# A fetch one step ahead of its scaling, and block work spread over seven steps, in a four-layer graph kernel

## The chip, the cores and the metric

The kernel runs on one core of one Trainium2 chip. The metric is the device time of one execution in microseconds (us), the median of three runs. The profiled execution is a run of its own, with a span (first to last instruction) and a time of its own.

## The reference

A graph has 6250 nodes of 128 features and 206,250 edges (sorted by target), each with a source, a target, a type of 8, a type of 5 and a weight. Four layers of message passing follow one another:

```
h = x
for W in (W_in, W_hid, W_out):                 # layers 0, 1, 2: 8 relations
    t   = einsum('nd,rdo->rno', h, W)
    agg = segment_sum(t[type8, src] * weight, dst)
    h   = relu(agg)                            # layer 2: no relu
x = layernorm(x + h)
t     = einsum('ni,rio->rno', x, weight5)      # layer 3: 5 relations, gated
score = sigmoid((x @ gate_weight.T)[src, type5] + gate_bias[type5, 0])
agg   = segment_sum(score * t[type5, src], dst)
x = layernorm(x + relu(agg + bias))
```

All of it is float32.

## The kernel before

A first phase (some 950 us, not touched by the change) sorts the edges into cells and writes tables of where each edge's row is to be found. Then the four layers run, each over 17 **batches** of edges, and each batch in 16 **steps** (`u` = 0 to 15). The engines have one instruction stream each, written out by hand step by step (a function `body` for each engine), and semaphores between them; nothing is planned at run time. Batches 2 to 13 stand in loops of two batches a turn (`Fori(1, 7)`), the rest is written out.

In one step of a layer these things happen, each for another batch or position:

- **Fetch** (`gather` of TensorE, line 1587). VectorE compares a line of source numbers with the partition number (`find_src`, line 1209) and makes one-hot matrices `src_hot`; four matmuls with the resident node rows `h_even` or `h_odd` pick 4 x 128 rows into PSUM (two buffers). `fetched` (line 308) says which fetch a step issues: the one `LEAD` = 4 steps on, in the next batch.
- **Scale and write** (`keep_gather` of ScalarE, line 904; `write_rows` of SP, line 509). ScalarE scales the fetched rows by the edge's weight, or in layer 3 by its gate, into one of four buffers `g_out`, and SP writes them to `fetched_rows` in memory. In layer 3 VectorE first sums the gate of each row from the fetched gate columns (`gate_slots`, lines 1251 and 1256). All of this uses `fetched` too, so a step's scaling follows the fetch of the same step.
- **Sum tiles** (`sum_tiles`, line 1608). SP loads rows that were written a batch before back in edge order (line 520), VectorE makes `code_hot` (line 1219), and four matmuls sum into `acc`; ScalarE copies that to `acc_sb` (`keep_sums`, line 912). There is one `acc`: the next step's matmuls wait for the copy.
- **Spills** (`sum_spills`, line 1631). Edges that found no cell: GpSimd gathers their rows from a table in memory by indirect DMA (line 677, 40 a batch, at most 20 ahead), and five matmuls in two steps sum them in `window`; VectorE adds `window` to `sums` (`add_spill`, line 1271) at the start of each even step.
- **Weights** (`apply_weights`, line 1618). At steps 0, 4, 8 and 12, ahead of all else, TensorE multiplies four steps' `acc_sb` by the 8 (layer 3: 5) weight matrices, and VectorE adds the result to `sums` at 8 node positions (line 1278). The positions are loaded into registers with `first_nodes` (line 1261): eight at steps 0, 4, 8, 12, and one more at steps 2, 6, 10, 14 for the spill's add.
- **Block work.** A block is 98 nodes; 64 blocks. From batch 2 on, each step belongs to a block whose sums are complete: `quad_block(i - 2, u // 4)`, at stage `u % 4`, so four steps a block. What is left of the last four blocks runs after the layer's last step.

In layers 0 and 1 a block is a relu, one transpose back to node rows, and three products (384, 384 and 256 columns) with the next layer's weights; ScalarE keeps these in `rows_out` and stores them in the table that the next layer's spills read.

In layer 2 a block's four stages are the following. Transposes and products share one PSUM bank (`turn` and `product`).

- Stage 0: ScalarE copies the block's sums (`relu_block`, line 765); TensorE transposes them behind its tiles (`turn_block`, line 1445); VectorE adds the residual and takes mean and variance (lines 1181 to 1185); ScalarE takes the square root (`root_block`, line 815).
- Stage 1: VectorE's reciprocal and normalized rows `hrow` (lines 1188 and 1195).
- Stage 2: ScalarE issues the transfer of `hrow` to `h_odd` (`norm_block`, line 824); TensorE transposes it back (`turn_norm`, line 1457); VectorE clears the sums.
- Stage 3: ScalarE keeps the transpose as `h_t` (line 835); TensorE makes the first product (two relations and the five gate columns, 261 columns) ahead of its fetch; VectorE adds the gate bias (line 1201); ScalarE takes the sigmoid (line 793), writes the gates (795) and scales two relations' rows by them (798); TensorE makes the second product (384 columns) behind its tiles, ScalarE scales three more and issues the store (808).

In layer 3 a block has the same stages 0 to 2 without `turn_norm`, and a store of the output rows (line 828) in place of the transfer.

What a step's order is on each engine: TensorE takes the weights, `fin_middle`, the fetch, spills, tiles, `fin_end`. ScalarE takes `fin_middle`, the scaling, `fin_begin`, `keep_sums`, `fin_end`. VectorE takes the spill's add, `code_hot`, `src_hot`, the gate sums (layer 3), the spill's one-hot, the group adds (stages 0 and 1), and then the block's stage (`fin`, line 1165).

Of the kernel before, what the change touches and what calls it, by code (L numbers as in the profile page):

```python
# [42 lines left out]
LEAD, LATE = 4, 14  # L43
# [20 lines left out]
def gnn_program(nc, x, src, dst, type5, type8, edge_w, w_in, w_hid, w_out, w_gated, gate_w, gate_b, bias, out):  # L64
# [9 lines left out]
    with ExitStack() as ctx:  # L74
# [98 lines left out]
        logits = [sb(f"logits{i}", [BS, R1]) for i in range(2)]  # L173
# [103 lines left out]
        logits_ready = sem("logits_ready")  # L277
# [30 lines left out]
        def fetched(layer, i, half, par, u):  # L308

            ahead = following(layer, i, half, par, 1 if u + LEAD < STEPS else 2)  # L310
            if ahead is None:
                return None
            to = (u + LEAD) % STEPS
# [11 lines left out]
        def first_fetches(layer):  # L325

            own = [(layer, 0, 0, 0, u) for u in range(0 if layer == 0 else LATE + 1, STEPS)]
            return own + [(layer, 1, 0, 1, u) for u in range(LEAD)]
# [20 lines left out]
        def quad_block(q, j):  # L349

            return q * 4 + j, q * 2 + j // 2, j

# [15 lines left out]
        def _(sp):  # L368
# [155 lines left out]
            def body(layer, i, half, par, fin):  # L524
                one, two = (following(layer, i, half, par, d) for d in (1, 2))
                for u in range(STEPS):
# [9 lines left out]
                    rows = fetched(layer, i, half, par, u)  # L536
# [9 lines left out]
            def hybrid_layer(layer):  # L546
# [10 lines left out]
                for rows in first_fetches(layer):  # L557
# [167 lines left out]
        def _(act):  # L725
# [58 lines left out]
            def keep_rows(layer, blk, c):  # L784
# [52 lines left out]
            def fin_middle(layer, blk, stage):  # L837
                if stage == 3 and layer == 2:
                    turned_norm(layer, blk)

            def fin_begin(layer, blk, stage, own):
                if stage == 0:
                    relu_block(layer, blk, own)
                if stage == 2 and layer >= 2:
                    norm_block(layer, blk)
                if stage == 3 and layer == 2:
                    keep_rows(layer, blk, 0)

            def fin_end(layer, blk, stage):
# [5 lines left out]
                else:  # L855
                    if stage == 0:
                        root_block(layer, blk)
                    if layer == 2 and stage == 3:
                        keep_rows(layer, blk, 1)

            def x_blocks(b):
                for j in range(4):
                    for stage in range(4):
                        fin_end(-1, quad_block(b, j), stage)
# [52 lines left out]
            def body(layer, i, half, par, fin):  # L917
                for u in range(STEPS):
                    j, stage = u // 4, u % 4
                    blk = quad_block(i - 2, j)  # L920
                    if fin:
                        fin_middle(layer, blk, stage)
                    rows = fetched(layer, i, half, par, u)
                    if rows:
                        keep_gather(*rows)
                    if fin:
                        fin_begin(layer, blk, stage, adds_before(layer, i, 0 if j == 0 else 4))
                    keep_sums(layer, i, u)
                    if fin:
                        fin_end(layer, blk, stage)  # L930

            def hybrid_layer(layer):
                for rows in first_fetches(layer):
# [8 lines left out]
                if layer < GATED:  # L942
                    keep_gather(*late_fetch(layer))
                for j in range(4):
                    for stage in range(4):
                        fin_middle(layer, quad_block(STEPS - 1, j), stage)
                        fin_begin(layer, quad_block(STEPS - 1, j), stage, BATCHES * ADDS * (layer + 1))
                        fin_end(layer, quad_block(STEPS - 1, j), stage)

            def general_layer(layer):  # L950
                def pair(k):
                    for buf in range(2):
                        for stage in range(4):
                            fin_middle(layer, pair_block(k, buf), stage)
# [773 lines left out]
```

## Time and profile before

| What | us |
|---|---|
| median of three runs | 5469.9 (5469.8 to 5474.0) |
| profiled execution, its own time | 5463.9 |
| its span, first to last instruction | 5462.1 |
| TensorE matmuls busy (share of the span) | 4412.7 (81%) |
| VectorE busy | 3175.8 (58%) |
| GpSimd busy | 2817.8 (52%) |
| ScalarE busy | 2395.3 (44%) |
| mean granted clock of TensorE | 0.868 |

Busy time is the union of an engine's instructions; waiting is not in it. In the profile's names PE is TensorE's matmuls and PEld its weight loads, DVE is VectorE, ACT ScalarE, POOL GpSimd, SP SyncE; a q behind a name is that engine's sequencer, which waits, branches and issues DMAs. `out<-in` names what an instruction writes and reads, `L1608` is line 1608 of the kernel. Each float32 matmul appears as two MATMUL records. "idle before" is the time that the engine stood idle ahead of an instruction, and the arrow names what ended it.

### The profile page before, as it was taken

How to read it: one execution, taken by the hardware profiler on the slowest of the kernel's cores; microseconds unless marked ns; L12 is line 12 of the kernel's file. 1: busy time of each engine (PE TensorE's matmuls, PEld its weight loads, DVE VectorE, ACT ScalarE, POOL GpSimd, SP SyncE). 2: the span in 40 equal slices, each digit the busy share in tenths (PEclk: the TensorE clock that was granted, in tenths of full speed). 3: DMA queues.
4: the chain of work that ended last, by engine and by line, in shares of the span. 5: the costliest groups of instructions: out<-in, count | busy, mean ns of one | idle time of the engine just before them, and what ended most of it. 6: DMA issues, size and time to landing. Idle time of an engine off the chain costs nothing. (4 is left out here: it accounts for less than half of the span.)

```text
span 5462.1 us, 118837 instructions
## 1 busy us (share of the span) xinstructions
PE 4412.7 (81%) x32615; PEld 3841.1 (70%) x32615; DVE 3175.8 (58%) x8619; ACT 2395.3 (44%) x7489; POOL 2817.8 (52%) x2761
## 2 busy tenths in 40 slices
PE   3556565799999989999998888877888778777787
PEld 2333333698888968888896877777777767767776
DVE  7999999555555535555553544444444446555565
ACT  1211111455555545555554455455555444434442
POOL 0000000477777747777774754444444347665665
PEclk7666667899999989999998978788778879998999
DMA  2111111688888868888886755555556557776775
GB/s 58 47 37 41 40 40 40 196 260 252 260 257 257 267 179 245 259 258 255 261 267 190 222 174 168 164 169 166 168 164 178 154 161 229 208 203 196 209 223 152
DMA packets 698792, 993.38 MB, mean 182 GB/s; under 512 B 137689, under 2 KB 463608, under 8 KB 698136
## 3 DMA queue, kind: packets, MB, share of 16 engines
q1 hardware_dynamic: 568056, 707.96, 40.8%
q0 software_dynamic: 87104, 178.43, 14.7%
q10 hardware_dynamic: 42976, 99.56, 5.6%
q8 instruction: 250, 4.10, 0.3%
q14 instruction: 406, 3.33, 0.2%
HBM read 596.92 MB, written 385.44 MB: 180 GB/s over the span
## 5 line engine op out<-in xcount | busy, mean ns | idle before, releaser
L677 POOL DMA_INDIRECT gathered<-table,rows_now x2720 | 2788.7, 1025 | 1800.4 <-issue 901.2
L904 ACT ACTIVATE g_out<-banks,scales 128x128 f32<-128x128 f32 x3264 | 931.6, 368 | 953.1 <-PE banks L1587 941.6
L1608 PE MATMUL banks<-code_hot,tiles 128*128 128x128 f32 x8704 | 1300.8, 296 | 43.8 <-DVE code_hot L1219 17.3
L1608 PEld LDWEIGHTS banks<-code_hot,tiles 128*128 128x128 f32 x8704 | 1140.5, 204 | 58.6 <-issue 26.8
L1631 PE MATMUL banks<-spill_hot,gathered 128*128 128x64 f32 x5440 | 782.7, 276 | 222.3 <-DVE sums L1271 164.2
L1631 PEld LDWEIGHTS banks<-spill_hot,gathered 128*128 128x128 f32 x5440 | 738.2, 201 | 253.5 <-DVE sums L1271 148.2
L1278 DVE TENSOR_TENSOR sums<-sums,banks 128x16 f32 x2176 | 371.6, 171 | 889.6 <-PE banks L1618 660.1
L1428 PE MATMUL banks<-wbuf,h_t 128*98 128x384 f32 (+2 forms) x1408 | 670.3, 564 | 152.9 <-ACT rows_out L798 85.7
L1219 DVE TENSOR_TENSOR code_hot<-iota,codes 128x512 f32<-128x512 f32 x1088 | 743.3, 684 | 2.9 <-issue 1.6
L1618 PEld LDWEIGHTS banks<-acc_sb,wbuf 128*128 128x128 f32 x3944 | 509.7, 207 | 205.5 <-issue 113.0
L1587 PEld LDWEIGHTS banks<-h_even,src_hot 98*128 98x128 f32 x4352 | 603.6, 210 | 70.9 <-issue 25.2
L1587 PE MATMUL banks<-h_even,src_hot 98*128 98x128 f32 x4352 | 641.3, 295 | 15.0 <-DVE src_hot L1209 9.5
L1618 PE MATMUL banks<-acc_sb,wbuf 128*128 128x128 f32 x3944 | 548.7, 295 | 110.6 <-ACT acc_sb L912 53.8
L912 ACT ACTIVATE acc_sb<-banks 128x256 f32<-128x256 f32 x1088 | 422.0, 388 | 445.9 <-PE banks L1608 444.2
L1587 PE MATMUL banks<-h_odd,src_hot 98*128 98x128 f32 (+1 forms) x4352 | 614.6, 286 | 1.4 <-issue 1.0
L1587 PEld LDWEIGHTS banks<-h_odd,src_hot 98*128 98x128 f32 x4352 | 568.4, 198 | 45.1 <-issue 22.8
L1209 DVE TENSOR_SCALAR src_hot<-src_line,part_f 98x512 f32<-98x512 bf16 x1088 | 527.7, 485 | 47.6 <-PE banks L1587 42.9
L1271 DVE TENSOR_TENSOR sums<-sums,banks 128x64 f32 x544 | 120.6, 222 | 707.5 <-PE banks L1631 433.2
L904 ACT ACTIVATE g_out<-banks,slot_gate 128x128 f32<-128x128 f32 x1088 | 311.2, 369 | 452.6 <-DVE slot_gate L1256 353.1
L803 ACT ACTIVATE rows_out<-banks 98x384 f32<-98x384 f32 (+1 forms) x576 | 262.4, 456 | 533.3 <-PE banks L1428 525.4
L658 POOL CAST rowf<-raw_i 96x512 f32<-96x512 int32 x17 | 23.0, 1352 | 789.6 <-DMA raw_w<-in_edge_weight 788.2
L1428 PEld LDWEIGHTS banks<-wbuf,h_t 128*98 128x98 f32 x1408 | 223.4, 196 | 233.0 <-issue 77.2
(162 smaller groups left out, 3190.6 us busy)
## 6 DMA issues: line engine op xcount, KB each, us to landing
fetched_rows<-g_out SPq DMA_DIRECT2D x1088, 256.0 KB
tiles<-fetched_rows SPq DMA_DIRECT2D x1088, 256.0 KB
src_line<-cell_src SPq DMA_DIRECT2D x272, 392.0 KB
table<-rows_out ACTq DMA_DIRECT2D x192, 392.0 KB
gathered<-table,rows_now POOLq DMA_INDIRECT x2720
table<-rows_out ACTq DMA_DIRECT2D x64, 245.0 KB
res<-in_x SPq DMA_DIRECT2D x126, 49.0 KB
h_odd<-hrow ACTq DMA_DIRECT2D x64, 49.0 KB
```

Source lines behind the costliest of these rows:

```text
L677: nc.gpsimd.indirect_dma_start(gathered[:, s, :], None, tables[layer % 2][0:NPAD * R0, :], bass.IndirectOffsetOnAxis(ap=rows_now[now][:, k ...
L803: last = nc.scalar.activation(rows_out[buf][0:BS, first:end], product[0:BS, 0:end - first], ACT.Copy)
L904: last = nc.scalar.activation(g_out[u % 4][:, k, :], fetch_ps(layer, u, k)[:, 0:D], ACT.Copy, scale=scale)
L912: nc.scalar.activation(acc_sb[u // 4 % 2][:, :, u % 4 * 2:u % 4 * 2 + 2, :].rearrange("p r g w -> p g r w"), acc[:, 0:2 * CODES].rearrange ...
L1209: nc.vector.tensor_scalar(src_hot[u % 2][:, :], src_line[u // 4][:, u % 4, :], part_f[0:BS, 0:1], None, ALU.is_equal).then_inc(src_hot_rea ...
L1219: nc.vector.tensor_tensor(code_hot[u % 2][:, :, :], iota1[:, :].unsqueeze(1).to_broadcast([P, 4, CODES]), codes[par][:, 4 * u:4 * u + 4].u ...
L1278: nc.vector.tensor_tensor(at, at, w_ps[:, g % 8 * WIN:(g % 8 + 1) * WIN], ALU.add).then_inc(added, 1)
L1428: nc.tensor.matmul(product[0:BS, 0:end - first], h_t[j % 2][:, :], wbuf[(layer + 1) % 2][:, first:end], start=True, stop=True).then_inc(mu ...
L1587: last = nc.tensor.matmul(fetch_ps(layer, u, k), src_hot[u % 2][:, k * P:(k + 1) * P], h_rows[layer % 2][:, 4 * u + k, 0:D + R1 if layer = ...
L1608: last = nc.tensor.matmul(acc[:, at:at + CODES], tiles[:, u % TILES, a, :], code_hot[u % 2][:, a, :], start=(a % 2 == 0), stop=(a % 2 == 1))
L1618: last = nc.tensor.matmul(w_ps[:, 0:P], w[:, r * D:(r + 1) * D], acc_sb[o % 2][:, r, :, :], start=(r == 0), stop=(r == rels - 1))
L1631: nc.tensor.matmul(window[:, 0:SWIN], gathered[:, a % RING, :], spill_hot[k % 2][:, q, :], start=(q == 0), stop=(q == PT - 1)).then_inc(sp ...
```

## The change

- `LEAD` becomes 5 for TensorE's fetch and VectorE's `src_hot`. A new `kept` gives ScalarE, SP and the gate sums the fetch four steps ahead, as before; these now follow the fetch by a step. On VectorE the gate sums move ahead of `code_hot`.
- In layers 2 and 3 a block's stages start in one block's four steps and end in the next one's. Per step, for the block `blk` and the one before, `old`: step 0 has `old`'s first product behind the fetch, ScalarE's sigmoid and first rows of `old`, and behind `keep_sums` the sums' copy of `blk`; step 1 the transpose behind the fetch, VectorE's variance; step 2 the square root, `old`'s second product and rows and its store, VectorE's normalization; step 3 the transfer to `h_odd`, the transpose back and `h_t`. The last block's products run after the layer.
- In layer 2 the gate bias joins the first product by a second matmul into the same PSUM columns; VectorE's add, its tile and its semaphore go, and the sigmoid reads PSUM.
- `first_nodes` loads nine positions at steps 0, 4, 8, 12 and none at the others.
- On TensorE and ScalarE batches 2 and 3 are written out, and the loop runs `Fori(2, 7)`.
- The fetch of the next layer's position 14, `late_fetch`, moves in layer 2 behind the first two stages of the last four blocks.

```diff
-LEAD, LATE = 4, 14
+LEAD, LATE = 5, 14
...
+        def kept(layer, i, half, par, u):
+
+            return fetched(layer, i, half, par, u, LEAD - 1)
...
+        def block_before(q, j):
+            return quad_block(q, j - 1) if j else quad_block(q - 1, 3)
...
# SP, body
-                    rows = fetched(layer, i, half, par, u)
+                    rows = kept(layer, i, half, par, u)
                     if rows:
                         write_rows(*rows)
...
# ScalarE
-                        act.wait_ge(logits_ready, b + 1)
-                        nc.scalar.activation(gates[buf][:, :], logits[buf][:, :], ACT.Sigmoid).then_inc(gates_ready, 1)
+                        nc.scalar.activation(gates[buf][:, :], product[0:BS, 256:256 + R1], ACT.Sigmoid).then_inc(gates_ready, 1)
...
+            def fin_begin(layer, blk, old, stage, own):
+
+                if layer < 2:
+                    if stage == 0:
+                        relu_block(layer, blk, own)
+                    return
+                if stage == 0 and layer == 2 and old:
+                    keep_rows(layer, old, 0)
+                if stage == 2:
+                    root_block(layer, blk)
+                if stage == 3:
                     norm_block(layer, blk)
+                    if layer == 2:
+                        turned_norm(layer, blk)
...
+                if stage == 0:
+                    relu_block(layer, blk, own)
+                if stage == 2 and layer == 2 and old:
+                    keep_rows(layer, old, 1)
+
+            def fin_last(layer, blk):
+                if layer == 2:
+                    for c in range(2):
+                        keep_rows(layer, blk, c)
...
# ScalarE, loop (TensorE's likewise)
-                for i in range(2):
-                    body(layer, i, 0, i, False)
-                with act.Fori(1, 7) as k:
+                for i in range(4):
+                    body(layer, i, i // 2, i % 2, i >= 2, i == 2)
+                with act.Fori(2, 7) as k:
...
# VectorE, fin
-                if stage == 0:
+                if stage == 1:
                     dve.wait_ge(turned, block_number(layer, b) + 1)
...
-                if stage == 1:
+                if stage == 2:
                     dve.wait_ge(std_ready, m + 1)
...
-                if stage == 3 and layer == 2:
-                    dve.wait_ge(multiplied, chunk_number(layer, b, 0) + 1)
-                    nc.vector.tensor_tensor(logits[buf][:, :], product[0:BS, 256:256 + R1], gate_b_all[0:BS, :], ALU.add
-                                            ).then_inc(logits_ready, 1)
...
# VectorE, add_before and last_starts
-                    start = starts[4] if u % 4 == 0 else first_nodes(i, SUPER * k, 1)[0]
+                    start = starts[4 if u % 4 == 0 else 8] if starts else first_nodes(i, 0, 1)[0]
...
-                    return first_nodes(i, u // 4 * 8 - 8, 8)
+                    return first_nodes(i, u // 4 * 8 - 8, 9)
...
# VectorE, body
+                    rows = kept(layer, i, half, par, u)
+                    if rows and rows[0] == GATED:
+                        gate_slots(*rows)
                     if u == 0:
                         dve.wait_ge(codes_loaded[now], uses(layer, half, par) * 16 + 16)
                     find_codes(layer, i, now, u)
                     rows = fetched(layer, i, half, par, u)
                     if rows:
                         find_after(rows)
-                        if rows[0] == GATED:
-                            gate_slots(*rows)
...
# TensorE, multiply
+                logits = layer == 2 and c == 0
+                last = nc.tensor.matmul(product[0:BS, 0:end - first], h_t[j % 2][:, :], wbuf[(layer + 1) % 2][:, first:end],
+                                        start=True, stop=not logits)
+                if logits:
+                    last = nc.tensor.matmul(product[0:BS, 256:256 + R1], ident[0:BS, 0:BS], gate_b_all[0:BS, :],
+                                            start=False, stop=True)
+                last.then_inc(multiplied, 1)
...
+            def fin_norm(layer, blk, old, stage):
+
+                if stage == 0 and layer == 2 and old:
+                    multiply(layer, old, 0)
+                if stage == 1:
+                    turn_block(layer, blk)
+                if stage == 2 and layer == 2 and old:
+                    pe.wait_ge(y_ready, blk[0] + 1)
+                    multiply(layer, old, 1)
+                if stage == 3 and layer == 2:
+                    turn_norm(layer, blk)
...
# TensorE, body
-                    if fin:
-                        fin_middle(layer, blk, stage)
                     rows = fetched(layer, i, half, par, u)
                     if rows:
                         gather(*rows)
+                    if fin and layer >= 2:
+                        fin_norm(layer, blk, None if first and j == 0 else block_before(i - 2, j), stage)
                     sum_spills(layer, i, u)
                     sum_tiles(layer, i, u)
-                    if fin:
+                    if fin and layer < 2:
                         fin_end(layer, blk, stage)
```

## Rows read from the trace of the kernel before

**Rows 1.** Stretches: length, busy PE, PEld, DVE, ACT, POOL (x instructions), clock, DMA share, GB/s.
```profile
2008.70:2950.40 941.70, 908.19 (x7135) 835.67 (x7135) 515.86 (x1534) 510.38 (x1630) 711.71 (x675) 0.98 0.85 255
3001.20:3108.90 107.70, 97.10 (x802) 93.98 (x801) 58.39 (x168) 48.02 (x157) 83.62 (x80) 0.97 0.81 236
3108.90:4369.70 1260.80, 1018.76 (x6279) 913.15 (x6278) 543.12 (x1756) 647.81 (x1894) 593.60 (x594) 0.80 0.57 168
4433.80:4536.60 102.80, 92.64 (x754) 89.77 (x753) 61.92 (x218) 45.88 (x159) 79.03 (x79) 0.96 0.85 254
4536.60:5441.70 905.10, 716.80 (x5515) 673.53 (x5514) 530.00 (x1928) 369.70 (x1251) 585.18 (x595) 0.95 0.72 206
```

**Rows 2.** TensorE's waits, layer 2, last 15 batches (us in total, times, longest).
```profile
PE banks L1631 <- DVE sums L1271: 77.5, 47, 1.9
PE banks L1428 <- ACT rows_out L798: 74.9, 58, 2.7
```

**Rows 3.** Waits of TensorE in layer 3's last 15 batches.
```profile
PE banks L1631 <- DVE sums L1271: 86.7, 48, 7.3
PE banks L1618 <- ACT acc_sb L912: 36.5, 54, 0.9
```

**Rows 4.** Waits of ScalarE in the same stretch.
```profile
ACT g_out L904 <- DVE slot_gate L1256: 319.1, 187, 3.2
```

**Rows 5.** GpSimd's groups, layer 1 (xcount, busy us, mean ns, idle before).
```profile
L677 POOL DMA_INDIRECT gathered<-table,rows_now x593 | 626.0, 1056 | 188.0 <-issue 162.8 <-PE banks L1631 25.3
```

**Rows 6.** Timeline of layer 1 (start us, us, engine, line, operation, xcount, idle before).
```profile
2519.23 0.78 PE L1631 MATMUL banks<-spill_hot,gathered 128*128 128x64 f32 x6
...
2519.84 1.11 PE L1608 MATMUL banks<-code_hot,tiles 128*128 128x128 f32 x8
...
2520.79 0.81 PE L1428 MATMUL banks<-wbuf,h_t 128*98 128x384 f32 x2
...
2521.44 1.06 PE L1587 MATMUL banks<-h_odd,src_hot 98*128 98x128 f32 x8
...
2522.33 0.56 PE L1631 MATMUL banks<-spill_hot,gathered 128*128 128x64 f32 x4
...
2524.38 2.05 PE L1618 MATMUL banks<-acc_sb,wbuf 128*128 128x128 f32 x16
...
2526.27 1.06 PE L1587 MATMUL banks<-h_odd,src_hot 98*128 98x128 f32 x8
```

**Rows 7.** Timeline of layer 2, all engines.
```profile
3618.44 3.78 PE L1618 MATMUL banks<-acc_sb,wbuf 128*128 128x128 f32 x16 [3.82 <-issue]
...
3625.70 0.30 ACT L765 ACTIVATE h_t<-sums 128x98 f32 x1
...
3626.24 0.29 PE L1445 MATMUL banks<-ident,h_t 128*98 128x128 f32 x1 [1.39 <-ACT h_t L765]
...
3627.38 0.18 DVE L1185 BATCH_NORM_AGGREGATE mean_var<-stats 98x2 f32<-98x6 f32 x1
...
3631.23 0.89 ACTq L824 DMA_DIRECT2D h_odd<-hrow  x1
...
3637.65 1.14 ACT L904 ACTIVATE g_out<-banks,scales 128x128 f32<-128x128 f32 x4 [2.99 <-PE banks L1587]
...
3638.81 1.28 ACT L793 ACT_TABLE_LOAD   x1
...
3640.11 0.21 ACT L793 ACTIVATE gates<-logits 98x5 f32<-98x5 f32 x1
...
3641.05 0.38 ACT L912 ACTIVATE acc_sb<-banks 128x256 f32<-128x256 f32 x1
...
3642.14 0.88 ACT L798 ACTIVATE rows_out<-banks,gates 98x128 f32<-98x128 f32 x3 [0.70 <-PE banks L1428]
...
3643.20 0.37 ACTq L808 DMA_DIRECT2D table<-rows_out  x1
```

**Rows 8.** What VectorE's comparison L1209 waits for, layer 1: us, times.
```profile
  PE banks L1587: 0.8, 4
```

More of the change, by code:

```diff
@@ L323, in after, with first_fetches @@
             return None if ahead is None else (*ahead, 0)
-        def first_fetches(layer):
+        def first_fetches(layer, lead=LEAD):
             own = [(layer, 0, 0, 0, u) for u in range(0 if layer == 0 else LATE + 1, STEPS)]
-            return own + [(layer, 1, 0, 1, u) for u in range(LEAD)]
+            return own + [(layer, 1, 0, 1, u) for u in range(lead)]
         def late_fetch(layer):
@@ L556, in hybrid_layer @@
                         load_line(0, 0, 0, 0, j)
-                for rows in first_fetches(layer):
+                for rows in first_fetches(layer, LEAD - 1):
                     if layer == 0 and rows[1:] in ((0, 0, 0, 8), (0, 0, 0, 12), (1, 0, 1, 0)):
@@ L915, in keep_sums, with body @@
                 ).then_inc(acc_kept, 1)
-            def body(layer, i, half, par, fin):
+            def body(layer, i, half, par, fin, first=False):
                 for u in range(STEPS):
                     j, stage = u // 4, u % 4
-                    blk = quad_block(i - 2, j)
-                    if fin:
-                        fin_middle(layer, blk, stage)
-                    rows = fetched(layer, i, half, par, u)
+                    blk, own = quad_block(i - 2, j), adds_before(layer, i, 0 if j == 0 else 4)
+                    old = None if first and j == 0 else block_before(i - 2, j)
+                    rows = kept(layer, i, half, par, u)
                     if rows:
@@ L1310, in body @@
                         add_before(layer, i, u, starts)
+                    rows = kept(layer, i, half, par, u)
+                    if rows and rows[0] == GATED:
+                        gate_slots(*rows)
                     if u == 0:
@@ L1335, in hybrid_layer @@
                     find_src(0, 0, 0, 0, 0)
-                for rows in first_fetches(layer):
+                for a, rows in enumerate(first_fetches(layer)):
                     find_after(rows)
-                    if layer == GATED:
-                        gate_slots(*rows)
+                    if layer == GATED and a:
+                        gate_slots(*first_fetches(layer)[a - 1])
                 for i in range(2):
@@ L1358, in hybrid_layer @@
                         fin(layer, quad_block(STEPS - 1, j), stage)
+                        if layer + 1 == GATED and j == 0 and stage == 1:
+                            gate_slots(*late_fetch(layer))
             def general_layer(layer):
@@ L1427, in multiply @@
                 first, end = (GATED_CHUNKS if layer == 2 else CHUNKS)[c]
-                nc.tensor.matmul(product[0:BS, 0:end - first], h_t[j % 2][:, :], wbuf[(layer + 1) % 2][:, first:end],
-                                 start=True, stop=True).then_inc(multiplied, 1)
+                logits = layer == 2 and c == 0
[5 more added lines that the diff above has]
+                last.then_inc(multiplied, 1)
             def turn_block(layer, blk):
@@ L1632, in sum_spills, with body @@
                                      start=(q == 0), stop=(q == PT - 1)).then_inc(spill_summed, 1)
-            def body(layer, i, half, par, fin):
+            def body(layer, i, half, par, fin, first=False):
                 begun = not (isinstance(i, int) and i == 0)
@@ L1659, in hybrid_layer @@
                     gather(*rows)
-                for i in range(2):
-                    body(layer, i, 0, i, False)
-                with pe.Fori(1, 7) as k:
+                for i in range(4):
+                    body(layer, i, i // 2, i % 2, i >= 2, i == 2)
+                with pe.Fori(2, 7) as k:
                     for par in range(2):
@@ L1666, in hybrid_layer @@
                     body(layer, i, i // 2, i % 2, True)
-                if layer < GATED:
+                if layer < 2:
                     gather(*late_fetch(layer))
```

91 lines of the change are left out of this document (43 added, 48 removed).

## Prediction

> **What bounds the kernel now.** I read the busy time by stretches first, then the waits, then three timelines. The stretches begin at the first tile matmul of a batch. A batch is 16 steps, or 4 blocks of work on finished nodes. Layer 1 takes 941.7 us for 17 batches with TensorE busy for 908 of them at clock 0.98: TensorE sets the pace there, and layer 0 has the same code. Layer 2 takes 107.7 us for its first two batches, which carry no block work, but 1260.8 us for the other 15 (60 blocks): 84.1 us a batch against 53.9, at clock 0.80 and with TensorE busy 81%. Layer 3 takes 102.8 us for two and 905.1 us for 15, 60.3 a batch [rows 1]. So some 450 us in layer 2 and 130 us in layer 3 lie above the pace of their first two batches, though a block adds only some 2 us of matmuls in layer 2 and 0.3 in layer 3.
>
> What ends TensorE's idle time in those stretches is the block: in layer 2 a spill matmul that waits for VectorE's sum (77.5 us), a product that waits for ScalarE's kept rows (74.9) [rows 2]; in layer 3 VectorE's sum again (86.7) and the kept accumulator (36.5) [rows 3], while ScalarE's scaling of fetched rows waits 319.1 us for a gate that VectorE computes from the same step's fetch [rows 4]. These are in-order queues that meet in one step.
>
> **The change part by part.**
>
> *Fetch five ahead, scale and write four ahead.* TensorE and VectorE issue a fetch one step sooner; ScalarE, SP and the gate sums of layer 3 stay where they were. No matmul is added: each layer has one more fetch in its prologue (0.89 us [rows 6]) and one less later. Layers 0 and 1: ScalarE loses a wait, but TensorE has nothing to gain, so 0. If I am wrong there, the bound is the idle share, 941.7 - 908.2 = 33 us a layer, either way.
>
> *The matmuls of a layer 2 block.* From start to start in layer 1: fetch 0.89, three spills 0.61 (two: 0.41 by their number), tiles 0.95, a 384-column product 0.65, weights 1.89 [rows 6]. A 261-column product is 0.44 by columns, a transpose 0.29 [rows 7]. The bias matmul (98 rows, 5 columns) is in no row: between nothing and the transpose's 0.29; I take 0.2. Sum: 1.89 + 4 x 0.89 + 2 x 0.61 + 2 x 0.41 + 4 x 0.95 + 0.44 + 0.2 + 0.65 + 2 x 0.29 = 13.2 us a block, if nothing waited.
>
> *The waits of a layer 2 block, by hand.* Zero is TensorE's start on the weights; a hand-off between engines costs about 0.2 (0.24 from the relu's end at 3626.00 to the transpose [rows 7]).
> - Step 0. TensorE: weights to 1.9, fetch 2.8, old block's product and bias 3.4, spills 4.0, tiles 5.0. ScalarE scales rows (1.14) by 1.1 and waits for the product until 3.6. From the sigmoid's table load to the kept sums it then needs 3641.05 - 3638.81 = 2.24 [rows 7]: 5.85; sums 0.38, relu 0.3: 6.4 (root and h_t below are taken at the relu's 0.30 too). If the load runs ahead of the wait, this is 1.28 sooner; I take the later.
> - Step 1. TensorE's fetch ends at 5.9, the transpose waits for the relu until 6.6 (stall 0.7), tiles end at 8.25. VectorE needs 3627.56 - 3626.24 = 1.32 from the transpose to the variance: 7.9. ScalarE: scale 7.5, sums 8.7.
> - Step 2. TensorE: fetch, second product (y is long there), spills, tiles to 11.35. VectorE's add of the spill sum falls at 8.2, ahead of the spill matmul at 9.8: the 77.5 us wait goes. So does one register load of the target node ahead of that add. ScalarE: scale 9.8, square root's table load 11.1, root 11.4, sums 11.8, three row blocks (0.88) 12.6, store issued by 13.2.
> - Step 3. TensorE's fetch ends at 12.25; the second transpose waits for the kept rows until 12.8 (stall 0.55), tiles end at 14.45. ScalarE: scale 14.3, with the 0.89 us issue of the h_odd transfer beside it, h_t 14.6, sums 15.0. The next weights start at 15.15 (stall 0.7).
>
> So 15.15 us a block, 2 of it stalls, and ScalarE is what is late next. Its own work is 4 x 1.14 + 4 x 0.38 + 2.24 + 1.28 + 3 x 0.3 + 0.88 = 11.4 us a block. What is queued behind its new wait for the first product are the sums and the relu, and TensorE waits for both. VectorE is busy 543 / 60 = 9 us a block [rows 1] and stands idle ahead of the transpose and the root. Ends: 13.2 + 0.7 (only the accumulator's wait left, as in layer 3: 36.5 us in 54 times [rows 3]) = 13.9; and 17.0, if the 0.89 issue is not hidden and each of the three stalls is 0.3 longer. I take 15.15, since it is built from rows of this layer.
>
> Layer 2: 60 x 15.15 = 909, five loop turns at 3.8 us idle each (`issue` ahead of the weights, [rows 7]) 19, less some 4 for the last batch's missing fetches: 924 against 1260.8, **337 us less**. With the ends: 412 less and 226 less. The clock comes with it: the first two batches, with TensorE busy 90% of the stretch, had 0.97 [rows 1], and 13.2 of 15.15 is 87%.
>
> The table loads deserve one look. Rows: the load takes 1.28 and the sigmoid starts 0.01 us behind its end (3638.81 + 1.28 against 3640.11 [rows 7]). The Trainium skill, "ScalarE: Activation LUTs" (section "What ACT_TABLE_LOAD costs"), counts a drain of about 1.38 us on top for every switch; that would, as an estimate, put the block near 17.9 (both loads lie on ScalarE's chain) and layer 2 at about 170 us less instead. By that rule, the trace disagrees: no such gap stands in the row.
>
> *Layer 3.* ScalarE's 319.1 us wait for the gate falls away, since the gates are summed from the step before; y, root and normalization come a step later, so VectorE does not stand still ahead of the spill's add (86.7) and the transpose finds the relu done. The accumulator's 36.5 stays. What comes next is GpSimd: 40 gathers a batch at 1.06 us with 162.8 / 593 = 0.27 between them where it waited for nobody [rows 5], 53 us a batch, 797 for 15. So of 905.1 - 797 = 108 us I take 85, the wait for VectorE's sum; ends 40 (half of that wait, if the order of VectorE's queue keeps the rest) and 108.
>
> *The rest.* Two batches are written out ahead of the loops of TensorE and ScalarE, so these turn once less a layer; VectorE and SP still turn, and hold them: 0, at best 4 x 3.8 = 15. The last blocks of layer 2 run alone; their chain keeps both table loads and adds the old block's rows at its end: 0, within 10 either way. The sigmoid reads PSUM in place of a VectorE add: that add (0.17 and its wait) goes with the above.
>
> Sum: 337 + 85 = 422 off the profiled 5463.9 gives 5042; the median of the three runs is 6 above the profiled one: **5050 us**.
>
> **The rivals.**
> 1. *ScalarE becomes the bound of layer 2 more than I counted.* For: 11.4 us of work, two table loads and two DMA issues in one in-order queue. At 18 us a block: 1080 + 19 - 4 = 1095, 166 less, with 40 of layer 3 gives 5264. Against: it stands 2.5 us idle in step 0 of my schedule. Chance 0.13.
> 2. *The stalls vanish almost whole*: 13.9 a block and GpSimd's pace in layer 3, with the 15 us of the loops: 412 + 108 + 15, 4935. For: a sigmoid load ahead of its wait. Chance 0.10.
> 3. *Lines late in every layer.* The line of source numbers behind a fetch (392 KB, two batches ahead) is now used one step sooner: 6 steps after its issue instead of 7, some 20 us at 3.4 us a step. From the point where it lands later than that, TensorE waits; one step late at each of 68 lines in four layers is 4 x 68 x 3.4 = 925 us against the 422, so 5970: slower. Against: VectorE's comparison waits only for TensorE in layer 1, 0.8 us in all, and never for a DMA [rows 8]; the DMA engines are at 0.85 there and at most that later [rows 1]. Chance 0.03.
> 4. *The new order gains nothing*: each wait removed returns as one between the two products in their one bank. Four hand-overs a block at the 1.3 us that the second product waits now (74.9 / 58 [rows 2]) would be 5.2 over 13.2, still 18.4; for no change they would have to cost 1.9 each. Chance 0.03: 5470.
>
> **How the numbers follow.** My forecast has 0.71, with its own range of 4960 to 5180 (block 14.3 to 16.7). The range, 4930 to 5230, takes in rival 2 and the better half of rival 1. About 0.2%, 11 us, is what a measurement can tell from no change: faster 0.94 (forecast, rivals 1 and 2), same 0.02, slower 0.04 (rival 3 and a share of 4).
>
> **What would show it.** In the new profile: no wait of the spill matmul for VectorE's sum in layer 2; the transposes' and weights' waits for ScalarE at 0.5 to 0.8 us each, 60 times; layer 2's 15 batches at 60 to 64 us each and a clock above 0.9; ScalarE's waits for the fetch of its own step and for the gate gone; GpSimd without waits for TensorE in layer 3. Layers 0 and 1 within 10 us of before. I am wrong if layer 2 stays above 1050 us for those batches, if a wait for a line or a tile appears, or if layers 0 and 1 move.

## The result, and the profile after

The changed kernel takes 4960.9 us (median of 4 runs, 4959.5 to 4968.2) against 5471.2: a ratio of 0.9074, 95% interval 0.9061 to 0.9086. The profiled execution has a span of 4957.7 us against 5462.1. From the first tile matmul of a layer to the end of its last, in us:

| kernel | total | layer 0 | layer 1 | layer 2 | layer 3 | L2, last 15 batches | L3, last 15 |
|---|---|---|---|---|---|---|---|
| before | 5471 | 932.2 | 942.7 | 1369.6 | 1008.5 | 1261.9 | 905.7 |
| after | 4961 | 910.1 | 930.2 | 1009.4 | 904.2 | 899.6 | 799.3 |

The four differences, -22.1, -12.5, -360.2 and -104.3, make 499 of the span's 504. Batch by batch, layer 2 is no longer one speed: in the written-out batches (2, 3, 14, 15, 16) 56.2 to 58.6 us, in the loop 60.0 to 60.3, and 62.7 to 64.2 where a new turn begins.

The stretches after (length, busy PE, PEld, DVE, ACT, POOL with instructions, clock, DMA share, GB/s): layer 1, layer 2's two first batches and its other 15, the same of layer 3 [rows 1].

```profile
1988.20:2917.30 929.10, 891.52 (x7125) 826.20 (x7125) 518.55 (x1533) 486.46 (x1630) 692.98 (x675) 0.99 0.85 259
2964.40:3074.30 109.90, 98.19 (x803) 95.52 (x803) 58.20 (x168) 45.39 (x160) 85.22 (x82) 0.95 0.81 241
3074.30:3973.60 899.30, 798.06 (x6389) 744.32 (x6388) 538.65 (x1696) 627.24 (x1882) 621.16 (x594) 0.98 0.80 235
4032.40:4137.30 104.90, 93.30 (x754) 90.75 (x753) 61.53 (x220) 45.64 (x160) 81.12 (x79) 0.95 0.82 244
4137.30:4935.50 798.20, 703.92 (x5507) 672.57 (x5506) 531.94 (x1923) 356.22 (x1236) 611.36 (x592) 0.94 0.81 233
```

In layer 2's 15 batches TensorE's idle time fell from 1260.8 - 1018.8 = 242.0 to 899.3 - 798.1 = 101.2 us, which is 141 of the 362. The other 221 are its busy time: the same matmuls, and the bias's, at a granted clock of 0.98 in place of 0.80 (its two levels, 1.2 and 2.4 GHz, are 0.5 and 1.0; both numbers are means over the stretch). So with each us of stall that went, 1.6 us of busy time went too; no run here parts the two. The prediction had that without saying so, since it took its matmuls from layer 1, at 0.98: 13.2 us a block, and 798.1 / 60 = 13.3 were measured.

TensorE's waits in those 15 batches of layer 2 (us in total, times, longest) [rows 2]:

```profile
PE banks L1648 <- ACT acc_sb L924: 38.3, 50, 1.3
PE banks L1477 <- ACT rows_out L802: 24.5, 59, 1.3
PE banks L1648 <- issue: 16.8, 8, 3.3
PE banks L1464 <- ACT h_t L770: 7.3, 14, 0.6
```

The waits for VectorE's sum and for the kept rows ahead of a product are gone; the weights wait for the accumulator's copy, the second transpose for ScalarE's rows.

The same of layer 3's 15 batches [rows 3], then ScalarE's [rows 4], then GpSimd's group there (xcount, busy us, mean ns, idle before):

```profile
PE banks L1661 <- DMA gathered<-table,rows_now: 43.4, 56, 1.9
PE banks L1648 <- ACT acc_sb L924: 28.8, 55, 0.6
```

```profile
ACT acc_sb L924 <- PE banks L1638: 392.0, 232, 5.6
ACT g_out L916 <- DVE slot_gate L1267: 41.0, 53, 5.3
```

```profile
L682 POOL DMA_INDIRECT gathered<-table,rows_now x592 | 611.5, 1033 | 180.4 <-issue 170.0 <-PE banks L1661 10.4
```

ScalarE now waits for TensorE and TensorE for gathered rows. GpSimd has only 10.4 us of idle time that waits for anybody: 611.5 + 180.4 = 791.9 of 798.2. By that it sets layer 3, which x8 tests.

One block of a loop batch of layer 2 and the next one, all engines (start us, us, engine, line, operation, idle before) [rows 7]:

```profile
3506.85 2.05 PE L1648 MATMUL banks<-acc_sb,wbuf 128*128 128x128 f32 x16 [0.88 <-issue]
...
3509.63 0.60 PE L1441 MATMUL banks<-wbuf,h_t 128*98 128x261 f32 x2
...
3510.07 0.26 PE L1444 MATMUL banks<-gate_b_all,ident 98*98 98x5 f32 x2
...
3510.19 0.86 PE L1661 MATMUL banks<-spill_hot,gathered 128*128 128x64 f32 x6
...
3510.44 1.28 ACT L797 ACT_TABLE_LOAD   x1 [2.68 <-PE banks L1444]
...
3511.73 0.18 ACT L797 ACTIVATE gates<-banks 98x5 f32<-98x5 f32 x1
...
3513.51 0.32 PE L1464 MATMUL banks<-ident,h_t 128*98 128x128 f32 x1 [0.62 <-ACT h_t L770]
...
3519.51 0.30 PE L1477 MATMUL banks<-ident,hrow 98*128 98x98 f32 x1 [0.36 <-ACT rows_out L802]
...
3522.09 2.05 PE L1648 MATMUL banks<-acc_sb,wbuf 128*128 128x128 f32 x16 [0.91 <-issue]
...
3523.01 1.28 ACT L797 ACT_TABLE_LOAD   x1
...
3525.60 0.18 ACT L797 ACTIVATE gates<-banks 98x5 f32<-98x5 f32 x1 [1.31 <-PE banks L1444]
...
3536.53 2.05 PE L1648 MATMUL banks<-acc_sb,wbuf 128*128 128x128 f32 x16 [0.88 <-ACT acc_sb L924]
```

From weights to weights 15.24 us, and 14.44 in the next block. In the first the table load stands behind the wait for the product; in the next one it runs ahead of it, and only the sigmoid waits. So it goes on: where no turn falls into them, the loop's blocks take by turns 15.0 to 15.3 us with the load behind and 14.4 to 14.6 with the load ahead, and in the written-out batches, where it is always ahead, most take 14.05.

### The profile page after: what moved, and what is told of

It is laid out like the page before. It is cut to its first block and busy times, and to the rows that moved or that the text cites. A ratio compares the mean times of both kernels' runs of the same rounds, so it can differ in the third digit from the quotient of the medians.

```text
span 4957.7 us, 117843 instructions
## 1 busy us (share of the span) xinstructions
PE 4155.7 (84%) x32743; PEld 3664.7 (74%) x32743; DVE 3181.4 (64%) x8555; ACT 2311.1 (47%) x7472; POOL 2849.7 (57%) x2761
## 5 line engine op out<-in xcount | busy, mean ns | idle before, releaser
L682 POOL DMA_INDIRECT gathered<-table,rows_now x2720 | 2819.1, 1036 | 1269.0 <-issue 935.2
L1638 PE MATMUL banks<-code_hot,tiles 128*128 128x128 f32 x8704 | 1233.4, 286 | 18.7 <-DMA tiles<-fetched_rows 14.5
L1638 PEld LDWEIGHTS banks<-code_hot,tiles 128*128 128x128 f32 x8704 | 1081.5, 195 | 21.9 <-DMA tiles<-fetched_rows 15.6
L1661 PE MATMUL banks<-spill_hot,gathered 128*128 128x64 f32 x5440 | 770.4, 270 | 78.9 <-DMA gathered<-table,rows_now 74.9
L1661 PEld LDWEIGHTS banks<-spill_hot,gathered 128*128 128x128 f32 x5440 | 727.9, 196 | 116.6 <-DMA gathered<-table,rows_now 88.2
L1441 PE MATMUL banks<-wbuf,h_t 128*98 128x384 f32 (+2 forms) x1408 | 618.2, 525 | 40.9 <-ACT rows_out L807 26.2
L1648 PE MATMUL banks<-acc_sb,wbuf 128*128 128x128 f32 x3944 | 531.6, 289 | 142.8 <-ACT acc_sb L924 83.2
L1648 PEld LDWEIGHTS banks<-acc_sb,wbuf 128*128 128x128 f32 x3944 | 479.2, 198 | 221.7 <-issue 121.8
L1617 PE MATMUL banks<-h_even,src_hot 98*128 98x128 f32 x4352 | 589.5, 280 | 13.1 <-DVE src_hot L1220 9.3
L1617 PEld LDWEIGHTS banks<-h_even,src_hot 98*128 98x128 f32 x4352 | 552.8, 196 | 50.3 <-issue 23.2
```

Source lines behind the costliest of these rows:

```text
L682: nc.gpsimd.indirect_dma_start(gathered[:, s, :], None, tables[layer % 2][0:NPAD * R0, :], bass.IndirectOffsetOnAxis(ap=rows_now[now][:, k ...
L1441: last = nc.tensor.matmul(product[0:BS, 0:end - first], h_t[j % 2][:, :], wbuf[(layer + 1) % 2][:, first:end], start=True, stop=not logits)
L1617: last = nc.tensor.matmul(fetch_ps(layer, u, k), src_hot[u % 2][:, k * P:(k + 1) * P], h_rows[layer % 2][:, 4 * u + k, 0:D + R1 if layer = ...
L1638: last = nc.tensor.matmul(acc[:, at:at + CODES], tiles[:, u % TILES, a, :], code_hot[u % 2][:, a, :], start=(a % 2 == 0), stop=(a % 2 == 1))
L1648: last = nc.tensor.matmul(w_ps[:, 0:P], w[:, r * D:(r + 1) * D], acc_sb[o % 2][:, r, :, :], start=(r == 0), stop=(r == rels - 1))
L1661: nc.tensor.matmul(window[:, 0:SWIN], gathered[:, a % RING, :], spill_hot[k % 2][:, q, :], start=(q == 0), stop=(q == PT - 1)).then_inc(sp ...
```

## The experiments

The theory: both parts take waits out of TensorE's order, layer 2 is then held by its hand-overs with ScalarE, and layer 3 by GpSimd. The layers of every version, as in the table above:

| version | total | ratio (95%) | layer 0 | layer 1 | layer 2 | layer 3 | L2, last 15 |
|---|---|---|---|---|---|---|---|
| x1_fetch_only | 5239.5 | 0.955 (0.9526-0.9575) | 918.4 | 933.8 | 1199.3 | 970.9 | 1090.5 |
| x2_same_step | 5170.3 | 0.944 (0.9418-0.9461) | 934.1 | 946.8 | 1106.4 | 976.5 | 998.7 |
| x3_two_loads | 4971.3 | 0.9076 (0.9061-0.9092) | 916.6 | 932.7 | 1012.4 | 898.2 | 900.4 |
| x4_no_sigmoid | 4945.0 | 0.9031 (0.9003-0.9059) | 914.2 | 927.7 | 994.6 | 903.9 | 883.6 |
| x5_act_straight | 4934.9 | 0.9007 (0.8977-0.9038) | 912.6 | 934.5 | 980.2 | 905.3 | 872.7 |
| x6_all_straight | 4908.6 | 0.896 (0.8933-0.8988) | 905.7 | 922.2 | 955.3 | 914.3 | 845.4 |
| x7_bias_vector | 5000.7 | 0.9126 (0.9108-0.9144) | 918.0 | 928.2 | 1032.4 | 905.8 | 923.5 |
| x8_half_rows | 4911.3 | 0.8971 (0.8944-0.8998) | 913.6 | 915.8 | 1003.5 | 872.3 | 894.0 |
| x9_fetch_first | 4874.4 | 0.8923 (0.8899-0.8946) | 909.3 | 923.5 | 920.7 | 910.2 | 812.3 |

**x1_fetch_only.** The kernel before with the fetch one step ahead of its scaling, and nothing else:

```diff
-LEAD, LATE = 4, 14
+LEAD, LATE = 5, 14
...
-                    rows = fetched(layer, i, half, par, u)      # ScalarE, SP, gate sums
+                    rows = kept(layer, i, half, par, u)
```

> The kernel before with one part of the change alone: fetch five ahead, scaling, writing and gate sums four ahead; block stages, gate bias, register loads and loops as before. Theory (the fetch step alone explains what layers 0 and 1 gained, because ScalarE no longer stands behind the same step's fetch and its relu comes sooner): layer 0 near 909 us and layer 1 near 929 for the 17 batches (before 931 and 942); in layer 3 ScalarE's wait for the gate goes and some 50 us with it; layer 2 gains 30 to 60; in all about 5340. Rival (layers 0 and 1 gained from the written-out batches or the single register load): they stay at 931 and 942, and the whole at 5390 or more. Of the full change's 510 us this part would be a quarter, the spread of the block stages the rest.

Layer 2 fell by 170 us where 30 to 60 were expected, and this part alone is nearly half of the change's 510 us, not a quarter. Layers 0 and 1, at 918.4 and 933.8, gained 14 and 9 us of the some 22 and 13 expected, and layer 3 38 of some 50: ScalarE's wait for the gate falls there to 100.0 us and does not go. Layer 2's last 15 batches and TensorE's waits in them:

```profile
3092.30:4182.80 1090.50, 923.59 (x6274) 834.41 (x6273) 542.90 (x1754) 635.04 (x1892) 602.15 (x594) 0.88 0.66 194
```

```profile
PE banks L1636 <- DVE sums L1275: 50.8, 47, 1.4
PE banks L1433 <- ACT h_t L839: 28.5, 57, 0.6
...
PE banks L1433 <- ACT rows_out L802: 11.7, 24, 0.6
```

Before, the product's wait for `h_t` was this:

```profile
PE banks L1428 <- ACT h_t L835: 29.1, 59, 1.0
```

So the two waits of [rows 2] lost 27 us (77.5 to 50.8) and 63 (74.9 to 11.7), while the one for `h_t` stays. Some smaller waits grew, and TensorE's idle time fell by 75 us in all (242.0 to 166.9). Its busy time fell by another 95 (1018.8 to 923.6), at a clock of 0.88 for 0.80.

**x2_same_step.** The other part alone: the changed kernel with `LEAD` at 4 and every `kept` back at the fetch of its own step (the same lines, reversed).

> The changed kernel with that part alone undone: fetch, scaling, writing and gate sums all four ahead, in the order of before. Theory: layers 0 and 1 return to 931 and 942 (+35 in all); in layer 2 ScalarE's scaling again waits for the fetch of its own step ahead of the sigmoid, 16.0 to 16.5 us a block instead of 15 (+60 to 90); in layer 3 VectorE's gate sums and ScalarE's wait for them come back (+50); in all about 5115. Rival (the spread alone does it all in layers 2 and 3): those two layers stay as they are, 4995.

The time is 5170 us where 5115 was expected. Layer 2's 15 batches take 998.7 us, some 16.6 a block: 99 more than the changed kernel for the 60 to 90 expected. Layer 3 takes 72 more for 50, and ScalarE's wait for the gate is back there (363.2 us). The rival, that these layers stay as they are, does not hold. TensorE's waits in layer 2's 15 batches, the first three:

```profile
PE banks L1476 <- ACT rows_out L802: 50.7, 59, 1.7
PE banks L1463 <- ACT rows_out L802: 38.5, 38, 1.5
PE banks L1647 <- ACT acc_sb L924: 33.8, 44, 1.2
```

So in layer 2 the fetch alone gives 170 us, the rest of the change without it 263, both 360: each takes away part of the same waits. That rest is the spread together with the bias, the register loads and the written-out batches; the spread was not run by itself. In layer 3 they give 38, 32 and 104, more together than apart. Layers 0 and 1 gain by the fetch (-13.8 and -8.9) and not without it (+1.9 and +4.1).

**x3_two_loads.** The changed kernel with the second register load of a node position as before:

```diff
-                    start = starts[4 if u % 4 == 0 else 8] if starts else first_nodes(i, 0, 1)[0]
+                    start = starts[4] if u % 4 == 0 else first_nodes(i, SUPER * k, 1)[0]
```

> The changed kernel with the register loads of before: eight node positions at steps 0, 4, 8, 12 and one more at steps 2, 6, 10, 14. Theory: VectorE has room by then in every layer, so nothing to 10 us more, 4961 to 4971. Rival (the load ahead of the spill's add was part of TensorE's wait for that add): 0.3 to 0.4 us at each of 64 places in layers 2 and 3, 40 to 50 us more, with a wait of the spill matmul for VectorE's sum in the waits.

As expected: 900.4 for 899.6 in layer 2's 15 batches, and a ratio of 0.9076 for 0.9074.

**x7_bias_vector.** The changed kernel with the gate's bias added by VectorE again (two more of VectorE's batches are written out for it):

```diff
-                        nc.scalar.activation(gates[buf][:, :], product[0:BS, 256:256 + R1], ACT.Sigmoid)
+                        act.wait_ge(logits_ready, b + 1)
+                        nc.scalar.activation(gates[buf][:, :], logits[buf][:, :], ACT.Sigmoid)
...
+                nc.vector.tensor_tensor(logits[j % 2][:, :], product[0:BS, 256:256 + R1], gate_b_all[0:BS, :], ALU.add
...
-                if logits:
-                    last = nc.tensor.matmul(product[0:BS, 256:256 + R1], ident[0:BS, 0:BS], gate_b_all[0:BS, :],
...
```

> The changed kernel with the gate bias added by VectorE again, in step 0 behind its group adds, and the sigmoid reading that sum (VectorE's batches 2 and 3 are written out for it). Theory: the sigmoid starts 0.3 to 0.5 us later, that is on ScalarE's chain, and 60 blocks of layer 2 make it 20 to 30 us slower, 4981 to 4991, in layer 2 alone. Rival (the sigmoid's table load runs in that time anyway, or VectorE is late behind its group adds): no difference, 4961; or, with VectorE late by a microsecond, 60 us.

Layer 2 is 23 us slower, as expected, and 6 more go where it hands over to layer 3. The time, 5001 us, is 10 above the expected range; by the ratios the difference is 28 us. In the changed kernel ScalarE waits 110.7 us (70.3 + 40.4) for the product in layer 2; here it waits for VectorE's sum:

```profile
ACT L800 <- DVE logits L1221: 144.8, 54, 4.5
```

So of the 360 us in layer 2 the bias on TensorE is worth some 23, against an add that stands in this place of VectorE's queue.

**x4_no_sigmoid.** To see whether the table load behind its wait is what a loop batch loses:

```diff
-  nc.scalar.activation(gates[buf][:, :], product[0:BS, 256:256 + R1], ACT.Sigmoid)
+  nc.scalar.activation(gates[buf][:, :], product[0:BS, 256:256 + R1], ACT.Relu)
```

> The changed kernel with a relu in place of the gate's sigmoid, so that no table has to be loaded between it and the square root (the gates' values are not the reference's). Theory (ScalarE's chain sets the block of layer 2, and TensorE's transposes and weights wait for it): the 15 batches of layer 2 fall from 899 us to 835 to 855, to TensorE's own 13.2 us and the accumulator's wait, or to GpSimd's 53 us a batch, 4905 to 4915 in all. Rival (TensorE or GpSimd sets it already): layer 2 stays at 890 or more.

A miss: layer 2's 15 batches take 883.6 us, not 835 to 855, though less than the rival's 890. Some 128 loads of 1.28 us go (the square root's too, since nothing switches the table any more), 164 us of ScalarE's time, and layer 2's 15 batches lose 16. The written-out ones do not move (56.2 to 57.9); the loop's fall from 60.0 to 58.0. In the written-out batches, where the sigmoid's load runs ahead of its wait, taking the loads out gains nothing.

**x5_act_straight.** ScalarE's layer 2 without its loop, all else as changed:

```diff
-                with act.Fori(2, 7) as k:
+                if layer != 2:
+                    with act.Fori(2, 7) as k: ...
-                for i in range(14, BATCHES):
+                for i in range(4 if layer == 2 else 14, BATCHES):
```

> The changed kernel with ScalarE's batches of layer 2 all written out in place of its loop, everything else the same. Theory (in the loop ScalarE's waits compare with register values, which takes sequencer instructions and puts a table load behind its wait; written-out batches of layer 2 took 56 to 57.7 us where the loop's took 60.0 and 63): the ten loop batches of layer 2 fall to 56 to 58, 30 to 50 us less in all. Rival (TensorE's or VectorE's loop makes the difference): layer 2 within 10 us of 899.

26 us less in all, 27 in the 15 batches, a little under the 30 to 50 expected. The loop's even batches fall from 60.0 to 56.3 and so meet the written-out ones; the batches with a turn stay at 61 to 63, while the other engines still turn. So the difference between 15.0 and 14.1 us a block is ScalarE's loop. By x4 about half of it is the load behind the wait; the rest was not taken apart.

**x6_all_straight.** All engines, all layers written out:

```diff
-                with pe.Fori(2, 7) as k:        # and ScalarE, VectorE, SP, GpSimd alike
-                    for par in range(2):
-                        body(layer, 2 * k + par, k, par, True)
-                for i in range(14, BATCHES):
+                for i in range(4, BATCHES):
                     body(layer, i, i // 2, i % 2, True)
```

> The changed kernel with all batches of all four layers written out on all five engines. Theory (a loop turn costs 3 to 4 us of idle time, four or five in each layer, and layer 2 gains what ScalarE's written-out batches gain): 4 x 15 = 60 less for the turns and 30 to 50 for layer 2, 4850 to 4870. Rival (written-out code has to be fetched as well, and its fetches stall the engines as the turns did): no gain, or slower than 4961.

A miss by 40 us: 4909 where 4850 to 4870 was expected. Layer 2 gains 54 us, each batch but the last 56.2; layers 0 and 1 gain 4 and 8 where some 15 each were expected; layer 3 takes 10 more, which the expectation had not allowed for. TensorE's waits in layer 2's 15 batches:

```profile
PE banks L1637 <- ACT acc_sb L919: 28.1, 59, 0.7
PE banks L1466 <- ACT rows_out L797: 28.0, 59, 1.3
```

**x8_half_rows.** Is it GpSimd that holds layer 3? Its gathers take 64 rows for 128 in layers 1 to 3:

```diff
-   gathered[:, s, :], None, tables[layer % 2][0:NPAD * R0, :],
+   gathered[0:n, s, :], None, tables[layer % 2][0:NPAD * R0, :],      # n = 64; 128 in layer 0
...
```

> The changed kernel with GpSimd's indirect gathers of layers 1 to 3 cut to 64 of 128 rows (half of the spilled edges are left out of those layers). Theory (GpSimd's gathers, 40 a batch at 1.03 + 0.29 us, set the pace of layer 3 only): if a gather of half the rows takes less time, layer 3's 15 batches fall from 798 us to 720 to 740, TensorE's own pace, and layers 1 and 2 stay within 10 us (TensorE and ScalarE set them). Rival (TensorE or VectorE sets layer 3): it stays at 790 or more although the gathers are shorter. Second rival (GpSimd also paces layers 1 and 2): these fall too. If the mean of a gather does not fall, the run tells nothing.

GpSimd's group in layer 3's 15 batches:

```profile
L683 POOL DMA_INDIRECT gathered<-table,rows_now x595 | 590.0, 992 | 181.5 <-issue 169.6 <-PE banks L1662 11.9
```

Half the rows make a gather only 0.041 us shorter (1033 to 992 ns). 595 x 0.041 = 24.4 us, and the 15 batches fell from 799.3 to 774.9, by 24.4, while TensorE's and VectorE's code stayed as it was. So layer 3 follows GpSimd. That the two agree to the tenth is chance: x4 and x5, which leave layer 3 alone, have 802.3. The gathers also move half the bytes, and no run parts that from their length. The expected 720 to 740 could not come with a gather that is hardly shorter. And the second rival holds in part: layer 1 fell by 14 us (930.2 to 915.8), more than the 10 allowed, with its gathers at 1000 ns for 1028. GpSimd is close to the pace there too.

**x9_fetch_first.** x6, with work put in front of its two waits:

```diff
+                    rows = fetched(layer, i, half, par, u)
+                    if rows:
+                        gather(*rows)
                     if u in (4, 8, 12):
                         apply_weights(layer, i, u // 4 - 1, adds_before(layer, i, u - 2))
-                    rows = fetched(layer, i, half, par, u)
-                    if rows:
-                        gather(*rows)
+                    if layer == 2 and stage == 3:
+                        sum_spills(layer, i, u)
                     if fin and layer >= 2:
                         fin_norm(...)
-                    sum_spills(layer, i, u)
+                    if not (layer == 2 and stage == 3):
+                        sum_spills(layer, i, u)
```

> All batches are written out on every engine as in the version that beat both kernels (4908.6 us), and two waits of TensorE in layer 2 get work put in front of them: the step's fetch goes ahead of the weights (which wait for ScalarE's copy of the accumulator, 28.1 us over 59 blocks there), and the spilled sums of a block's fourth step go ahead of the back-transpose (which waits for ScalarE's normalised rows, 28.0 us over 59 blocks). Theory (these waits end nothing but themselves, so what is put in front of them hides them): the last 15 batches of layer 2 fall from 845 to 800-815 us, layers 0 and 1 by 0-10 each, layer 3 stays (GpSimd sets it), total 4850-4875. Rival (ScalarE's own turn sets the step, so the wait shows up in front of the next instruction instead): layer 2 stays within 835-850, total 4895-4915.

The theory holds for layer 2: both waits all but vanish, and its 15 batches take 812.3. Layers 0 and 1 gain nothing (+3.6 and +1.3), and the time is at the upper end of its range. The last 15 batches of layers 2 and 3, and TensorE's waits in layer 2:

```profile
3066.10:3878.30 812.20, 780.33 (x6389) 737.76 (x6388) 531.52 (x1698) 624.82 (x1882) 618.76 (x594) 1.00 0.89 259
4038.90:4845.20 806.30, 710.59 (x5510) 686.89 (x5509) 519.97 (x1925) 351.23 (x1236) 617.35 (x594) 0.92 0.79 231
```

```profile
PE banks L1606 <- ACT g_out L911: 18.7, 54, 0.4
PE banks L1466 <- ACT rows_out L797: 3.8, 5, 0.9
PE banks L1637 <- ACT acc_sb L919: 2.0, 1, 2.0
```

The 15 last batches now take 814, 816, 812 and 806 us in the four layers. GpSimd's 594 gathers of layer 2 with the time between them fill 800 of the 812, and TensorE is busy for 780. At 4874 us this version is 0.8923 of the kernel before (0.8899 to 0.8946) and ahead of both kernels.

## Why the prediction was right, and where it was off

**The mechanism and the place.** 4961 was measured for 5050 predicted, at the low end of the forecast's own range (4960). Layers 2 and 3 carry 465 of the 504 us, where 422 were put, and the waits that were to go went: the spill matmul's for VectorE's sum in layer 2 is 0.8 us of 77.5. All three terms, layer 2, layer 3 and layers 0 and 1, came out larger than put.

**Layer 2, 337 expected, 362 measured.** The hand schedule holds almost to the tenth in those blocks of the loop that have the load behind the wait, as it assumed. From the start of the weights: product and bias done after 3.4 (the next matmul starts at 3.34), the load behind its wait at 3.6 (3.59), first transpose at 6.6 (6.66), second at 12.8 (12.66), next weights at 15.15 (15.24). The bias matmul that no row had costs 0.12 from start to start, not 0.2. What was off is the size for the other blocks: I put the table load behind the wait in every block, and in written-out code, and in every second block of the loop, it runs ahead. With it ahead the first transpose does not stall: its wait stands in the trace 26 times (14 of them above; for 12 the trace names no releaser), not 60. The five written-out batches took 286 us for the some 299 that 15.15 a block gives; most of their blocks, at 14.05, are near the end of 13.9. The rest is four loop turns of 2.7 to 4.2 us in place of five of 3.8, and 15.0 a block in the loop's batches for 15.15.

**The drain.** The Trainium skill, "ScalarE: Activation LUTs" (section "What ACT_TABLE_LOAD costs"), gives about 1283 ns for the load and 1380 ns of drain on top for each switch. The trace agrees with the load (1.28) and disagrees with the drain: 3510.44 + 1.28 = 3511.72, and the sigmoid starts at 3511.73. The blocks near 17.9 that followed from it did not come.

**Layer 3, 85 expected, 107 measured.** GpSimd's floor of 797 us was worked out from layer 1 (600 gathers at its 1.33 us make 798), and 798.2 were measured. Of the 108 I took only VectorE's part; nothing of the rest stayed. I also wrote that the wait for the gate falls away: 41.0 of the 319.1 us stay. Yet the accumulator's wait did stay (28.8 for 36.5): in a layer that GpSimd sets it costs nothing of its own.

**Layers 0 and 1, nothing expected, 35 measured: the step that failed.** "ScalarE loses a wait, but TensorE has nothing to gain" was wrong. The wait is ScalarE's in layer 1, its last 15 batches, before and after:

```profile
ACT g_out L904 <- PE banks L1587: 257.1, 232, 7.0
```

```profile
ACT g_out L916 <- PE banks L1617: 12.1, 2, 6.3
```

It stood in ScalarE's queue ahead of the block's relu, and TensorE's transpose stood behind that relu. From the start of a step's tile sums to the transpose's start the median fell from 1.034 to 0.947 us, and to the spill matmul behind the transpose and its fetch from 2.19 to 1.95, in both layers. In x1, the fetch alone, it is 1.95 too, and in x2, without it, 2.19. That is 0.24 us in each of 60 blocks, some 15 a layer, the size of x1's 13.8 and 8.9. What is left of the 22.1 and 12.5 stays open: batch 3 of layer 0, which lost its loop turn, took 58.7 us before, 59.8 in x1, 53.9 in x2 and 53.3 after, but x2 loses that again in its last batch (58.7 for 53.2 before), x6, without any turn, gains only 4.4 and 8.0, and versions with the same code in these layers (the change, x4, x5) differ by 4 us in layer 0 and 7 in layer 1. The prediction had the turns under "the rest", at 0 and at best 15. Both layers' gains lie within its bound of 33 a layer, but of its signs of being wrong one came: "if layers 0 and 1 move". Another, a wait for a tile, does appear, 14.5 us in the whole execution, but it was there before (12.4).

**The rivals.** Rival 1, ScalarE at 18 us a block, did not come: 15.0 in the loop. Nor did rival 4: in layer 2's 15 batches TensorE's products wait 0.4 us in all. Rival 2 came half true: GpSimd's pace in layer 3, 14.1 a block outside the loop, 15.0 in it; 4961 lies between it (4935) and the forecast. Rival 3 has a single wait for a line of source numbers in the whole execution, 2.7 us.

## What to carry to other kernels

When two in-order engines meet in every step, let each work on what the other finished a step before; count what stands behind a removed wait in its queue, even where the waiting engine isn't the bound, because the bound may wait for it (x1's 23 of the 35 us in layers 0 and 1 here). Where the clock is below full, look at busy time as well as at stalls: in layer 2, 141 us less idle time came with 221 us less busy time. Then look for the next floor from the start: here it was the rate at which GpSimd issues gathers, 40 times some 1.32 us a batch, and it set layer 3 to within 2 us of what the kernel before showed for layer 1.

## What the runs showed of the hardware that was not expected

- A table load does not always wait with the operation it is for. In layer 2, 25 of 55 waits ended with the load behind them (70.3 us), 30 with the load already done (40.4 us). With the load behind, a loop block took 15.0 to 15.3 us, with the load ahead 14.4 to 14.6: some 0.6 us, half of the load's 1.28. ScalarE's waits for the product there:

```profile
ACT L797 <- PE banks L1444: 70.3, 25, 4.4
ACT gates L797 <- PE banks L1444: 40.4, 30, 3.5
```

- An indirect gather of 64 rows took 992 ns on average in layer 3 and one of 128 rows 1033 ns. The rows hardly count: gathers of 128 rows differ more among stretches (985 ns in layer 3 before, 1056 in layer 1 before).
- Writing the loops out is worth 52 us of 4961 in x6. That layer 3 is 10 us longer there is in part GpSimd's gathers, 1045 ns on average for 1033 (594 x 0.012 = 7 us); why they are longer stays open.
